# Node stage of a graph-network kernel: one input summed by a transfer, ScalarE's round reordered

## The chip, the cores and the metric

One Trainium2 chip, one of its cores. The metric is the device time of one execution in microseconds (us). A core has TensorE (PE: matmuls, and weight loads as PEld), VectorE (DVE), ScalarE (ACT), GpSimd (POOL) and SyncE (SP). Each has an instruction queue of its own, worked off in order; semaphores order them among each other. SP, ACT and POOL issue transfers (DMA) between the main memory and the on-chip memory.

## The reference, cut to what matters

The program first spreads node features over a graph ten times, then runs one graph-network layer, each with a residual and a layer norm. The change touches only the last stage, the node network:

```python
h_nodes = _mlp(nodes, self_layers)
messages = _mlp(msg_in, msg_layers)
aggr = jax.ops.segment_sum(messages, r, num_segments=N_NODES)
return _mlp(h_nodes + eps * h_nodes + aggr, node_layers)
```

where `_mlp` does, for each of its two layers, `x = _layernorm(jax.nn.relu(x @ W + b), g, beta)`. The program's last line is a layer norm over `x` plus this result.

There are 50,000 nodes of 64 features, and the two layers of the network have 128 and 64. All of it is fp32.

## The kernel before

The nodes lie as 128 partitions x 392 columns x 64 features. The node stage is the last of the program and takes them in 49 rounds of 8 columns (two halves of 4): 128 x 512 elements per op on DVE. The four parts of a node's input lie in main memory: `aggr_src[0]` and `aggr_src[1]` (two tables of the message sums), `node_sums` (the other part of these sums) and `self_out` (the self network's output, with 1 + eps in it).

Every engine has a function `node_round(r, b)` (b = r mod 2, the buffer), in which the steps of several rounds are interleaved by hand: while round r's inputs are transposed, round r-1 is in its second layer, r-2 in the first part of its norm, r-3 in the second, and r-4 in the final norm. Rounds 0 to 8 are written out, 9 to 48 are a loop, and four more let the pipeline run empty. The order of the calls in these functions is the order in each engine's queue.

The inputs. SP loads `aggr_src[0]` into `e_agg[b]` (L589), `node_sums` into `e_sum[b]` and `self_out` into `e_self[b]` (L591), once the adds of round r-2 have freed the buffers (semaphore `e_step`). POOL (L786, `second_sums`) waits until `e_agg[b]` is loaded and lets a transfer add `aggr_src[1]` onto it. DVE (`node_inputs`) then adds `e_sum` and `e_agg` (L1538) and that and `e_self` (L1544). SP also loads the residual `x1` (L596) and stores the output (L601, L605).

The steps named below, with the line of before:

| engine | step | line |
|---|---|---|
| DVE | `node_inputs(r)`: two adds | L1538, L1544 |
| DVE | `hidden_var(r-2)` (from ACT's mean squares), two halves; `hidden_var_0` | L1332, L1339 |
| DVE | `u_vars(r-3)`: sum over the squares; `final_vars(r-4)` | L1371, L1568 |
| DVE | inverses of three roots: `u_rs`, `hidden_rs`, `final_rs` | L1376, L1344, L1573 |
| DVE | `norm`, `scale_hidden` (two halves), `gain`, `add_c0`, `bias` | L1382, L1350, L1387, L1355, L1392 |
| DVE | `residual`, `u_sums`, `final_sums`, `u_centre`, `final_centre`, `final_norm` | L1551, L1360, L1556, L1365, L1561, L1580 |
| ACT | `mean_squares(r-2)`, two halves | L917 |
| ACT | `transposed_rows(r)`: copy of PE's transposes out of PSUM | L900 |
| ACT | roots: `u_dev(r-3)`, `hidden_dev(r-2)`, `final_dev(r-4)` | L940, L923, L996 |
| ACT | `relu(r-2)`, between DVE's `add_c0` and `u_sums` | L928 |
| ACT | first layer's relu `hidden(r)` and its `squares`, two halves each | L906, L911 |
| ACT | `u_squares(r-2)`, `final_squares(r-3)` | L934, L989 |
| PE | transposes of r; second layer of r-1 (L1756); first layer of r; means of the squares of r-1 (L1765) | L1732, L1744 |

PE also runs matmuls whose result nobody reads (L1749) between those of the second layer and of the means.

## Time and profile before

| | |
|---|---|
| median of 3 runs | 7679.11 us (7678.23 to 7688.36) |
| profiled execution | 7685.0 us, its span from the first to the last instruction 7683.2 us |
| DVE busy in the span | 4866.2 us (63%) |
| POOL | 5373.5 us (70%) |
| PE | 3085.7 us (40%) |
| ACT | 1224.5 us (16%) |
| node stage, first add of round 0 to that of round 48 | 7126.78 to 7641.93 us |

The shares of the whole span are averages over stages with different limits: most of the span belongs to the graph passes and the message and self networks ahead, which the change leaves alone. What bounds the node stage is read from its own stretch. "Idle before" is the time in which an engine stood still ahead of an instruction, with what released it. Ops that follow each other on an engine overlap a little, so starts are a better measure of what an op costs than durations. The granted clock is given as a share of TensorE's full 2.4 GHz.

### The profile page before, as it was taken

How to read it: one execution, taken by the hardware profiler on the slowest of the kernel's cores; microseconds unless marked ns; L12 is line 12 of the kernel's file. 1: busy time of each engine (PE TensorE's matmuls, PEld its weight loads, DVE VectorE, ACT ScalarE, POOL GpSimd, SP SyncE). 2: the span in 40 equal slices, each digit the busy share in tenths (PEclk: the TensorE clock that was granted, in tenths of full speed). 3: DMA queues.
4: the chain of work that ended last, by engine and by line, in shares of the span. 5: the costliest groups of instructions: out<-in, count | busy, mean ns of one | idle time of the engine just before them, and what ended most of it. 6: DMA issues, size and time to landing. Idle time of an engine off the chain costs nothing. (4 is left out here: it accounts for less than half of the span.)

```text
span 7683.2 us, 113838 instructions
## 1 busy us (share of the span) xinstructions
PE 3085.7 (40%) x14164; PEld 2224.7 (29%) x14164; DVE 4866.2 (63%) x14883; ACT 1224.5 (16%) x3141; POOL 5373.5 (70%) x5181
## 2 busy tenths in 40 slices
PE   6653301111111111111111112138777775788776
PEld 1110001111111111111111111127666664666666
DVE  8966645545445455444554555668888886777798
ACT  0000000000000000000000001224444443444444
POOL 7777777777777777777777777767888887776000
PEclk7655555555555555555555555556666666777787
DMA  4433233333333343343333344544444443554554
GB/s 129 142 98 68 60 64 81 87 76 81 78 85 81 78 85 83 75 85 78 81 85 77 81 91 95 102 97 77 77 78 78 78 77 59 133 135 117 145 142 118
DMA packets 1240097, 697.98 MB, mean 91 GB/s; under 512 B 836746, under 2 KB 1101930, under 8 KB 1239268
## 3 DMA queue, kind: packets, MB, share of 16 engines
q0 software_dynamic: 215680, 193.40, 17.9%
q1 hardware_dynamic: 576559, 340.12, 15.3%
q10 hardware_dynamic: 447478, 161.13, 8.9%
q14 instruction: 354, 2.90, 0.1%
q8 instruction: 26, 0.43, 0.0%
HBM read 409.09 MB, written 304.10 MB: 93 GB/s over the span
## 5 line engine op out<-in xcount | busy, mean ns | idle before, releaser
L689 POOL DMA_INDIRECT got<-run_sums,idx x3528 | 3376.7, 957 | 1096.9 <-issue 1078.6
L1252 DVE TENSOR_TENSOR got<-got,weight 128x256 f32<-128x256 f32 x882 | 376.2, 427 | 1471.8 <-DMA got<-run_sums,idx 1470.4
L1168 DVE SCALAR_TENSOR_TENSOR sums<-sums,same,got 128x64 f32<-128x64 f32 x3528 | 1008.5, 286 | 397.6 <-DVE got L1254 39.4
L1681 PE MATMUL ps<-first_row_t 128*128 128x64 f32 x784 | 270.2, 448 | 1670.4 <-DVE first_row_t L1147 1662.3
L876 ACT ACTIVATE late<-sums,end 128x64 f32<-128x64 f32 x392 | 104.2, 336 | 4924.0 <-DVE sums L1168 4924.0
L1681 PE MATMUL ps<-late,first_row_t 128*128 128x64 f32 x784 | 270.0, 448 | 1299.6 <-DVE first_row_t L1147 1295.9
L758 POOL DMA_INDIRECT aggr_src<-xw,m_add x392 | 652.5, 1665 | 141.4 <-issue 88.5
L1681 PEld LDWEIGHTS ps<-first_row_t 128*128 128x128 f32 x784 | 196.5, 311 | 1744.1 <-DVE first_row_t L1147 1735.8
L1749 PE MATMUL ps<-lo_iota,hi_iota 128*128 128x392 f16 x1568 | 596.0, 389 | 0.0
L1681 PEld LDWEIGHTS ps<-late,first_row_t 128*128 128x128 f32 x784 | 196.4, 311 | 1373.2 <-DVE first_row_t L1147 1369.3
L1765 PEld LDWEIGHTS ps<-mean_h,xw 128*128 128x128 f32 x3136 | 552.4, 239 | 2.1 <-issue 2.0
L748 POOL DMA_INDIRECT xw<-run_sums,m_src x392 | 439.7, 1122 | 143.8 <-issue 118.1
L778 POOL DMA_INDIRECT xw<-totals,e_idx x392 | 439.6, 1121 | 127.4 <-issue 115.8
L1765 PE MATMUL ps<-mean_h,xw 128*128 128x1 f32 x3136 | 507.2, 261 | 0.0
L682 POOL DMA_INDIRECT got<-in_x,first_row_t x392 | 399.5, 1019 | 137.8 <-issue 117.0
L1254 DVE TENSOR_TENSOR got<-got,xw 128x256 f32<-128x256 f32 x882 | 375.5, 426 | 118.5 <-DVE got L1252 6.7
L786 POOL DMA_DIRECT2D xw<-aggr_src x49 | 41.9, 855 | 515.7 <-DMA xw<-aggr_src 504.9
L1744 PE MATMUL ps<-xw,w_msg 96*128 96x512 f32 x392 | 283.7, 863 | 196.4 <-DVE xw L1350 193.1
L1645 PE MATMUL ps<-row_table,late 128*128 128x392 f16 x392 | 189.5, 483 | 376.6 <-DVE late L1117 370.2
L1749 PEld LDWEIGHTS ps<-lo_iota,hi_iota 128*128 128x128 f16 x1568 | 305.1, 195 | 87.8 <-issue 87.8
L1155 DVE SCALAR_TENSOR_TENSOR step_sum<-step_sum,step_keep,ps 128x64 f32<-128x64 f32 x784 | 219.7, 280 | 147.7 <-PE ps L1681 85.4
L1756 PE MATMUL ps<-wc_msg,xw 128*128 128x65 f32 x1568 | 233.0, 312 | 68.1 <-ACT xw L906 68.1
(250 smaller groups left out, 7535.3 us busy)
## 6 DMA issues: line engine op xcount, KB each, us to landing
run_sums<-sums SPq DMA_DIRECT2D x882, 128.0 KB, 2.3
got<-run_sums,idx POOLq DMA_INDIRECT x3528
step_dst<-dst_vals ACTq DMA_DIRECT2D x392, 64.0 KB
late<-dst_vals ACTq DMA_DIRECT2D x392, 64.0 KB
dst_x<-step_sum ACTq DMA_DIRECT2D x784, 32.0 KB
aggr_src<-zeros ACTq DMA_DIRECT2D x28, 896.0 KB
totals<-xw SPq DMA_DIRECT2D x196, 128.0 KB, 2.2
src_x<-got SPq DMA_DIRECT2D x14, 896.0 KB, 3.8
```

Of the source, the lines that this page charges most:

```text
L682: pool.indirect_dma_start(got[g % 2][:, t, :], None, A["x"][:, :], OFF(ap=first_row_t[:, g * U + t:g * U + t + 1], axis=0)).then_inc(gathe ...
L689: pool.indirect_dma_start(got[b][:, t, :], None, table, OFF(ap=idx[b][:, t:t + 1], axis=0)).then_inc(gathered[b][t // CH], 16)
L748: pool.indirect_dma_start(x_in[b][:, t, :], None, run_sums[LAST][:, :], OFF(ap=m_src[b][:, t:t + 1], axis=0)).then_inc(m_got[b], 16)
L758: pool.indirect_dma_start(aggr_src[t % 2][:, :], OFF(ap=m_add[o][:, t:t + 1], axis=0), dsum[o][:, t, :], None, compute_op=ALU.add).then_in ...
L778: pool.indirect_dma_start(e_got[b][:, t, :], None, totals[:, :], OFF(ap=e_idx[b][:, t:t + 1], axis=0)).then_inc(e_gathered[b], 16)
L1168: V.scalar_tensor_tensor(sums[b][:, t, :], prev, same[:, ds(g * U + t, 1)], rows_s[:, t - c * CH, :], ALU.mult, ALU.add).then_inc(scanned, 1)
L1252: V.tensor_tensor(rows_c, rows_c, bc(step_weight[:, at], D), ALU.mult).then_inc(scaled, 1)
L1254: V.tensor_tensor(rows_c, rows_c, xw[:, at, :], ALU.add).then_inc(scaled, 1)
L1681: M(ps_step[h % 2], step_hot[h % 2], step_x[h], start=True, stop=True).then_inc(step_mm, 1)
L1744: M(bank(s, b)[:, :], weights, rows_t, start=True, stop=True).then_inc(h_done, 1)
L1749: M(ps[7][:, 0:T], hi_iota[:, :], lo_iota[:, :], start=True, stop=True)
L1765: ins = M(output(s, b)[:, t, D + 1:D + 2], sq[b][s][:, t * P:(t + 1) * P], mean_h[:, :], start=True, stop=True)
```

## The change

Three edits, all in the node stage. First, `e_self` and its load on SP go. POOL's step (`add_inputs`) waits until its transfer of `aggr_src[1]` has landed, and then lets a second transfer add `self_out` onto the same buffer; DVE adds once, `e_sum` and `e_agg`, after both. Second, ACT's round gets another order: the mean squares and all three roots first, then the copy of the transposed rows, the first layer's squares (now of round r-1), the relu, the two other squares, and the first layer's relu last. Third, DVE's round takes `u_vars` ahead of `hidden_var`, and `norm` ahead of `hidden_rs`. PE waits for one add of a round in place of two. The diff's pieces are those of SP, POOL, ACT, and DVE's `node_inputs` and `node_round`.

```diff
             def node_round(r, b):
                 if live(r, NROUNDS):
                     if later(r, 2):
-                        sp.wait_ge(e_step, 2 * (r - 1))
+                        sp.wait_ge(e_step, r - 1)
                     sp.dma_start(e_agg[b], agg_g[0][:, nodes(r), :]).then_inc(self_loaded[b], 16)
-                    for t, a in ((e_sum, nsum_g), (e_self, self_g)):
-                        sp.dma_start(t[b], a[:, nodes(r), :]).then_inc(e_loaded[b], 16)
+                    sp.dma_start(e_sum[b], nsum_g[:, nodes(r), :]).then_inc(e_loaded[b], 16)
...
-            def second_sums(r, b):
+            def add_inputs(r, b):
                 pool.wait_ge(self_loaded[b], 16 * ((NROUNDS + 1 - b) // 2) + 8 * (r - b + 2))
                 passed()
                 pool.dma_start(e_agg[b], agg_g[1][:, nodes(r), :], accum_op=ALU.add).then_inc(e_added[b], 16)
+                pool.wait_ge(e_added[b], 16 * (r - b + 1))
+                passed()
+                pool.dma_start(e_agg[b], self_g[:, nodes(r), :], accum_op=ALU.add).then_inc(e_added[b], 16)
...
             def node_round(r, b):
                 mean_squares(NODE, r - 2, b)
-                transposed_rows(NODE, r)
                 u_dev(NODE, r - 3)
                 hidden_dev(NODE, r - 2)
+                final_dev(r - 4)
+                transposed_rows(NODE, r)
+                squares(NODE, r - 1, 1 - b)
                 relu(NODE, r - 2, b)
-                final_dev(r - 4)
-                hidden(NODE, r, b)
-                squares(NODE, r, b)
                 u_squares(NODE, r - 2, b)
                 final_squares(r - 3, 1 - b)
+                hidden(NODE, r, b)
...
             def node_inputs(r, b):
                 if live(r, NROUNDS):
-                    dve.wait_ge(e_loaded[b], 16 * (r - b + 2))
-                    dve.wait_ge(e_added[b], 8 * (r - b + 2))
-                    V.tensor_tensor(e_sum[b], e_sum[b], e_agg[b], ALU.add).then_inc(e_step, 1)
+                    dve.wait_ge(e_loaded[b], 8 * (r - b + 2))
+                    dve.wait_ge(e_added[b], 16 * (r - b + 2))
...
-                    dve.wait_ge(e_step, 2 * r + 1)
-                    V.tensor_tensor(e_x[b], e_sum[b], e_self[b], ALU.add).then_inc(e_step, 1)
+                    V.tensor_tensor(e_x[b], e_sum[b], e_agg[b], ALU.add).then_inc(e_step, 1)
...
             def node_round(r, b):
                 o = 1 - b
                 node_inputs(r, b)
+                u_vars(NODE, r - 3, o)
                 hidden_var(NODE, r - 2, b)
-                u_vars(NODE, r - 3, o)
                 hidden_var_0(NODE, r - 2)
                 final_vars(r - 4, b)
                 u_rs(NODE, r - 3)
+                norm(NODE, r - 3, o, e_y[o], lambda: None)
                 hidden_rs(NODE, r - 2)
-                norm(NODE, r - 3, o, e_y[o], lambda: None)
                 scale_hidden(NODE, r - 2, b)
```

On ACT the change stands as follows in a round that is written out (round 5). Each row is a line, an operation, its operands and the semaphores that it waits for; nearly all tiles of the stage lie in one buffer, `xw`, so go by the lines. Before:

```order
L917 ACTIVATE xw<-ps 128x4 [waits v1_ready,q_done] x2
L900 ACTIVATE xw<-ps 128x512 [waits h_done,t_done]
L940 ACTIVATE xw<-xw,eps_mlp 128x8 [waits rs2_ready,var_ready]
L923 ACTIVATE xw<-xw,eps_mlp 128x8 [waits rs_ready,v1c_ready]
L928 ACTIVATE xw<-xw 128x512 [waits u_ready]
L996 ACTIVATE xw<-xw,eps_out 128x8 [waits f_norm]
L906 ACTIVATE xw<-ps,cols_node 128x512 [waits q_done,h_done] x2
L911 ACTIVATE xw<-xw 128x512 [waits ht_ready] x2
L934 ACTIVATE xw<-xw 128x512 [waits var_ready,centred]
L989 ACTIVATE xw<-xw 128x512 [waits f_norm,f_row]
```

The same round on ACT in the changed kernel, where the lines of ACT's functions are two higher (L919 is L917 of before):

```order
L919 ACTIVATE xw<-ps 128x4 [waits v1_ready,q_done] x2
L942 ACTIVATE xw<-xw,eps_mlp 128x8 [waits rs2_ready,var_ready]
L925 ACTIVATE xw<-xw,eps_mlp 128x8 [waits rs_ready,v1c_ready]
L998 ACTIVATE xw<-xw,eps_out 128x8 [waits f_norm]
L902 ACTIVATE xw<-ps 128x512 [waits h_done,t_done]
L913 ACTIVATE xw<-xw 128x512 [waits ht_ready] x2
L930 ACTIVATE xw<-xw 128x512 [waits u_ready]
L936 ACTIVATE xw<-xw 128x512 [waits var_ready,centred]
L991 ACTIVATE xw<-xw 128x512 [waits f_norm,f_row]
L908 ACTIVATE xw<-ps,cols_node 128x512 [waits q_done,h_done] x2
```

The copy (L900, now L902) has moved behind the three roots, the pair of first-layer activations (L906, now L908) from the middle to the end, right ahead of the next round's mean squares.

DVE's round from its inputs to `scale_hidden`, before (round 8, written out too):

```order
L1538 TENSOR_TENSOR xw<-xw 128x512 [waits e_added0,e_loaded0]
L1544 TENSOR_TENSOR xw<-xw 128x512 [waits e_step,t_done]
L1332 SCALAR_TENSOR_TENSOR xw<-xw,ps 128x4 [waits msq_ready] x2
L1371 TENSOR_REDUCE xw<-xw 128x8 [waits sd2_ready,usq_ready]
L1339 TENSOR_SCALAR xw<-xw 128x8 [waits sd_ready,v1_ready]
L1568 TENSOR_REDUCE xw<-xw 128x8 [waits f_sd,f_sq]
L1376 RECIPROCAL xw<-xw 128x8 [waits sd2_ready]
L1344 RECIPROCAL xw<-xw 128x8 [waits sd_ready]
L1382 TENSOR_TENSOR xw<-xw 128x512 [waits rs2_ready]
L1350 TENSOR_TENSOR xw<-ps,xw 128x4x64 [waits normed,rs_ready] x2
```

The same stretch on DVE in the changed kernel (L1334 is L1332 of before, and so on; L1567 is L1568):

```order
L1544 TENSOR_TENSOR xw<-xw 128x512 [waits t_done,e_added0,e_loaded0]
L1373 TENSOR_REDUCE xw<-xw 128x8 [waits sd2_ready,usq_ready]
L1334 SCALAR_TENSOR_TENSOR xw<-xw,ps 128x4 [waits msq_ready] x2
L1341 TENSOR_SCALAR xw<-xw 128x8 [waits sd_ready,v1_ready]
L1567 TENSOR_REDUCE xw<-xw 128x8 [waits f_sd,f_sq]
L1378 RECIPROCAL xw<-xw 128x8 [waits sd2_ready]
L1384 TENSOR_TENSOR xw<-xw 128x512 [waits rs2_ready]
L1346 RECIPROCAL xw<-xw 128x8 [waits sd_ready]
L1352 TENSOR_TENSOR xw<-ps,xw 128x4x64 [waits normed,rs_ready] x2
```

One add is gone; the sum over the squares has moved ahead of the two halves of `hidden_var`, and the second reciprocal behind `norm`, so that three results are now used by the instruction that follows.

## Rows read from the trace of the kernel before

**Rows 1.** Stage table, steady rounds: stretch, length, busy PE, PEld, DVE, ACT, POOL, granted clock, DMA share, GB/s.
```profile
7167.35:7641.93 474.58, 371.10 (x2409) 324.23 (x2409) 427.68 (x947) 229.54 (x561) 35.77 (x42) 0.81 0.53 140
```

**Rows 2.** DVE in order of time, first add of rounds 5 and 48: start, length.
```profile
7167.35 0.69 DVE L1538 TENSOR_TENSOR xw<-xw 128x512 f32<-128x512 f32 x1
...
7641.93 0.68 DVE L1538 TENSOR_TENSOR xw<-xw 128x512 f32<-128x512 f32 x1
```

**Rows 3.** Waits from 7190 to 7620: total us, times, longest.
```profile
ACT xw L928 <- DVE xw L1355: 112.1, 39, 2.9
...
DVE xw L1376 <- ACT xw L940: 27.6, 39, 0.9
...
DVE xw L1573 <- ACT xw L996: 13.5, 39, 0.3
```

**Rows 4.** DVE in order of time, a steady round; in brackets idle time before and releaser.
```profile
7310.88 0.69 DVE L1538 TENSOR_TENSOR xw<-xw 128x512 f32<-128x512 f32 x1
7311.60 0.69 DVE L1544 TENSOR_TENSOR xw<-xw 128x512 f32<-128x512 f32 x1
7312.21 0.22 DVE L1332 SCALAR_TENSOR_TENSOR xw<-xw,ps 128x4 f32<-128x4 f32 x2
7312.35 0.68 DVE L1371 TENSOR_REDUCE xw<-xw 128x8 f32<-128x512 f32 x1
...
7314.59 0.20 DVE L1376 RECIPROCAL xw<-xw 128x8 f32<-128x8 f32 x1 [0.90 <-ACT xw L940]
...
7314.90 0.69 DVE L1382 TENSOR_TENSOR xw<-xw 128x512 f32<-128x512 f32 x1
```

**Rows 5.** ACT in order of time, around the same round.
```profile
7307.05 1.25 ACT L906 ACTIVATE xw<-ps,cols_node 128x512 f32<-128x512 f32 x2
...
7310.48 0.63 ACT L989 ACTIVATE xw<-xw 128x512 f32<-128x512 f32 x1
7311.01 0.22 ACT L917 ACTIVATE xw<-ps 128x4 f32<-128x4 f32 x2
7313.70 0.60 ACT L900 ACTIVATE xw<-ps 128x512 f32<-128x512 f32 x1 [2.47 <-PE ps L1732]
7314.20 0.29 ACT L940 ACTIVATE xw<-xw,eps_mlp 128x8 f32<-128x8 f32 x1
```

**Rows 6.** DVE at the end of the self stage, results used at once.
```profile
7088.25 0.23 DVE L1332 SCALAR_TENSOR_TENSOR xw<-xw,ps 128x4 f32<-128x4 f32 x2 [1.22 <-ACT xw L917]
7088.57 0.17 DVE L1339 TENSOR_SCALAR xw<-xw 128x8 f32<-128x8 f32 x1
...
7112.71 0.20 DVE L1376 RECIPROCAL xw<-xw 128x8 f32<-128x8 f32 x1 [0.49 <-ACT xw L940]
7113.00 0.69 DVE L1382 TENSOR_TENSOR xw<-xw 128x512 f32<-128x512 f32 x1
```

**Rows 7.** Input transfers: SP's load, POOL's add, and all 49 adds' us to landing.
```profile
7313.11 0.38 SPq L589 DMA_DIRECT2D xw<-aggr_src  x1
...
7316.46 0.85 POOL L786 DMA_DIRECT2D xw<-aggr_src  x1 [9.69 <-DMA xw<-aggr_src]
...
DMA to landing us min/median/max: 3.9/4.1/6.4
```

**Rows 8.** DMA queues from 7190 to 7620: packets, MB, share of 16 engines.
```profile
q1 hardware_dynamic: 28676, 51.10, 37.9%
q0 software_dynamic: 5616, 10.23, 16.2%
```

**Rows 9.** PE in order of time: the transposes of three rounds that follow each other.
```profile
7301.65 0.65 PE L1732 MATMUL ps<-ident,xw 128*128 128x128 f32 x4 [1.36 <-DVE xw L1544]
...
7312.43 1.11 PE L1732 MATMUL ps<-ident,xw 128*128 128x128 f32 x4 [3.71 <-DVE xw L1544]
...
7323.63 0.58 PE L1732 MATMUL ps<-ident,xw 128*128 128x128 f32 x3 [2.03 <-DVE xw L1544]
```

**Rows 10.** DVE in order of time, the first add of round 2.
```profile
7138.00 0.69 DVE L1538 TENSOR_TENSOR xw<-xw 128x512 f32<-128x512 f32 x1 [8.32 <-DMA xw<-aggr_src]
```

More of the change, by code:

```diff
@@ L227, in build_program @@
         used[0] = 0
-        e_sum, e_self, e_x1, e_sq, e_out = ([carve(NS * Q, D) for _ in range(2)] for _ in range(5))
+        e_sum, e_x1, e_sq, e_out = ([carve(NS * Q, D) for _ in range(2)] for _ in range(4))
         used[0] = max(used[0], for_messages)
@@ L786, in second_sums @@
                 pool.dma_start(e_agg[b], agg_g[1][:, nodes(r), :], accum_op=ALU.add).then_inc(e_added[b], 16)
[L788 removed]
+                pool.wait_ge(e_added[b], 16 * (r - b + 1))
+                passed()
+                pool.dma_start(e_agg[b], self_g[:, nodes(r), :], accum_op=ALU.add).then_inc(e_added[b], 16)
+            rounds(pool, NROUNDS, LEAD_N, 0, add_inputs)
         @program.scalar
```

5 lines of the change are left out of this document (2 added, 3 removed).

## The prediction

> **What bounds the kernel now.** I read the stage table first. In the steady part of the node stage [rows 1] VectorE (DVE) is busy 427.7 of 474.6 us, TensorE (PE) 371.1, ScalarE (ACT) 229.5, GpSimd (POOL) 35.8: DVE sets the pace, and what counts is its work per round plus the time in which it stands still. The starts of its first instruction [rows 2] give the length of a round: round 5 begins at 7167.35 and round 48 at 7641.93, so 474.58 / 43 = 11.04 us. The list of waits [rows 3] then says what DVE stands still for: in 39 rounds 27.6 us for the square root that L1376 inverts (0.71 us a round) and 13.5 us for the one that L1573 inverts (0.35). Nothing in the stage waits for the inputs of a round.
>
> One round in order of time shows why. DVE [rows 4] starts its sum over the squares (L1371) at 7312.35 and wants the root two full ops and a few short ones later, at about 7313.6; it gets it at 7314.59. ACT [rows 5] could have taken the root soon after the sum, but L900, the copy of the transposed rows, stands ahead of it in ACT's order, and L900 had waited 2.47 us for PE; the root (L940) started at 7314.20. PE was late because its transposes follow the inputs and then ran slowly: after 3.71 us of idle time the four transposes took 1.11 us, where a round earlier, after 1.36 us, they took 0.65 [rows 9]: the granted clock had fallen. The second wait is of the same kind: the last root (L996) stands behind the relu (L928), which waits for DVE's L1355, 112.1 us in 39 rounds [rows 3].
>
> **The change, part by part.** All terms are from start to start on DVE; ops of 512 elements last 0.69 us and overlap the next by 0.08, so they cost 0.61 (L1544 to L1332 in [rows 4]).
>
> *Removed: one add.* L1538 to L1544 takes 0.72 us [rows 4] (the second add needs the first). 0.72 a round.
>
> *Removed: both waits for roots.* With the three roots ahead of the copy, the root for L1376 can follow its sum at once, while DVE still has L1332 (twice), L1339 and L1568 to do before it asks; the last root is done before the relu begins. A wait costs its idle time and the lost overlap: 0.71 + 0.08 = 0.79 and 0.35 + 0.08 = 0.43. Together 1.22 a round.
>
> *Added on DVE: results used at once.* Before, L1371 stood between L1332 and L1339, and L1332 cost 0.14 (7312.21 to 7312.35). Now L1339 follows directly, which takes 0.32 in [rows 6] (7088.25 to 7088.57): +0.18. Before, L1376 to L1382, with the other reciprocal between, took 0.31 [rows 4]. Now a reciprocal is twice followed at once by its user, 0.29 each by L1376 to L1382 in [rows 6]: 0.58, +0.27.
>
> *Added: a wait for the mean squares (L917).* The two relu activations of the first layer (L906) now come last in ACT's round, between the final squares (L989) and the next round's L917, on which DVE's L1332 waits. L917 followed L989 by 0.53 us [rows 5], at 7311.01, which is 0.13 after the round's first add at 7310.88 [rows 4]. The pair takes 1.25 [rows 5], so L917 would start about 1.3 after the round's start and its first half would be there at about 1.5. DVE now reaches L1332 after two full ops, at 0.61 + 0.60 = 1.21. So it waits about 0.3. No row shows this pairing. It can be nothing, if the pair starts earlier than I think; from above I bound it by 0.79, the stall that it replaces. I take 0.3, nearest to the rows.
>
> *Moved and covered.* The squares of the first layer (L911, two) now run a round later, in ACT's wait for L1355 ahead of the relu: that wait is 112.1 / 39 = 2.9 us a round [rows 3], and two activations of this size take 1.25 [rows 5]. PE needs them only after its second layer and first layer, and TensorE's order isn't changed. If that cover failed, the relu would start late, and DVE has three ops (L1392, L1573, L1551; 1.3 us) before it asks for it.
>
> *Moved and covered: the self output.* SP issues one load less (its queue then holds two loads, the x1 load and the stores), and POOL issues a second accumulating transfer after waiting for the first to land. In steady rounds SP's first load went out 2.2 us after the round's start (7313.11 against 7310.88), POOL's add 3.35 later (7316.46), and it landed in 4.1 us, at most 6.4 [rows 7]. With L for a landing and 0.7 us for POOL to answer one (an estimate, part of those 3.35), the inputs of a round are complete 2.2 + 3.35 + L + 0.7 + L after the round two before it began: 14.5 us at L = 4.1, 19.1 at 6.4. Two rounds of 9.85 are 19.7. So it stays hidden, with 5.2 us to spare at the median and 0.6 at the maximum. Behind POOL's new wait stands only the next round's first add, which isn't due until a round later.
>
> *Start of the stage.* Here nothing hides the second transfer. Round 2, like round 0, waited for its inputs before (DVE began it at 7138.00 after 8.32 us of waiting [rows 10]). Round 0 is late by 0.7 + L, 4.8 to 7.1; round 1's first add stands on POOL behind round 0's wait, so round 2 may be about 8 late. After that the shorter rounds win some back, as the next ones aren't full and DVE must wait for inputs anyway. I take 4 us lost by round 5, between 0 and 12.
>
> **Sum.** Per round 0.72 + 1.22 - 0.18 - 0.27 - 0.30 = 1.19, so 9.85 us. For rounds 5 to 48, 44 x 1.19 = 52; less 4 at the start: 48 us. The last partial rounds I leave at nothing. The profiled execution took 7685.0 (span 7683.2), 5.9 above the median of the three runs (7679.11); so 7637 for it, and 7631 for the median. Bounds: the wait for L917 at 0 and at 0.79 gives 1.49 and 0.70 a round, 66 and 31 us; with the start at 0 and 12: 66 to 19 us gained, 7613 to 7660.
>
> **A transfer rule weighed.** In the steady window the plain loads and stores of SP filled 37.9% of the 16 DMA engines, and POOL's adds 16.2%, for a fifth of the bytes [rows 8]: per byte an add occupies them twice as long. Five of the six transfers of a round are plain, so one costs 7.6%, and exchanging one for an add takes 54% to 63%, or 70% at the shorter round. The Trainium skill, in "DMA: Bandwidth & Descriptors" (section "Issuing engines are not separate DMA queues"), says that transfers from all queues run on the same 16 engines and interleave; by that rule POOL's second add is not free because it left SP's queue, and landings stretch. The two shares add up in this trace (54.1% together, 0.53 in the stage table), which agrees. What it would make of the time is the first rival.
>
> **The rivals.**
> *Inputs late (the other side).* The round can't be shorter than (6.25 + 2L) / 2. It binds above L = 6.7, eats the gain at L = 7.9, and beyond that the kernel is slower: at L = 9 a round is 12.1, 1.1 x 44 + 8 = 56 us slower, 7735. For it: 70% DMA occupancy, and the landing of 6.4 in the trace. Against it: the median of 4.1 at 54%. At L = 7.3 the gain is 0.6 x 44 - 8 = 18 us.
> *PE becomes the bound.* ACT's first layer waits for PE at the end of ACT's round, so a slow PE would now hold L917 and DVE. A PE round with a slow beginning took 9.17 us [rows 9] (7312.43 to 7323.63, less 2.03 of idle time), 0.7 below my round. The granted clock was 0.81 of 2.4 GHz on average [rows 1]; if it fell to about 0.67, the PE round would be 9.17 x 0.81 / 0.67 = 11.1 and the gain gone; at 1.2 GHz throughout it would be near 15, some 160 us slower (7840). Against it: PE's idle time per round shrinks, and the clock fell after idle time.
> *The stall only changes its place.* If L1332 waits for L917 about as long as L1376 did for its root, and more dependent pairs cost 0.3, what is left is near 0.4 x 44, some 10 to 19 us: 7660 to 7669.
>
> **Chances.** Forecast (19 to 66 us gained) 0.77; stall moved 0.11; inputs late 0.07; PE 0.05. A measurement of this kernel can tell about 0.2% (15 us) from no change. Of these cases faster holds the first, half or more of the second (0.08) and 0.03 of the others: 0.88. Unchanged: 0.03 + 0.03 = 0.06. Slower: 0.06 from inputs and PE. The range takes the forecast's own bounds, 7613 to 7660, with some room below for the waits' share: 7607 to 7661.
>
> **What would show it.** L1538 gone and DVE's first op of a round followed by the sum over squares in 0.61; no wait of DVE for the roots; a new wait of about 0.3 for L917's activations; rounds of 9.85 from round 5 on; POOL with two adds a round and DVE never waiting for them after round 4; round 0 some 6 us later. Wrong it is if DVE's first op waits for a transfer in steady rounds, if the wait for the mean squares is near 0.8, if a new wait stands before L1360 (the relu late because of the squares), or if the granted clock drops below 0.7.

## The result, and the profile after

The changed kernel takes 7648.27 us (median of 5 runs, 7644.59 to 7657.32) against 7685.48 for the kernel before on the same chip (5 runs, 7678.23 to 7693.38): a ratio of 0.9952, 95% interval 0.994 to 0.9963, some 37 us. That is faster by more than 0.2% and inside the forecast range, but 17 us above the forecast time; 6 of these are the kernel before itself, which the forecast took at 7679.11. The profiled execution took 7647.47 us with a span of 7645.8, 37.4 less than the span of before.

In the changed kernel's lines the helpers of ScalarE (ACT) and VectorE (DVE) stand two lower, L1332 is now L1334 and L1371 is L1373, and the node stage's own one higher, L1568 is L1567. The first instruction of a round is now L1544.

**Where the 37 us came from.** DVE in order of time, the first add of rounds 5 and 48 (start, length), which answers to [rows 2]:

```profile
7171.49 0.68 DVE L1544 TENSOR_TENSOR xw<-xw 128x512 f32<-128x512 f32 x1
...
7605.67 0.69 DVE L1544 TENSOR_TENSOR xw<-xw 128x512 f32<-128x512 f32 x1
```

Rounds 5 to 48 take 434.18 us instead of 474.58, 40.4 less: 10.10 a round where 11.04 stood, and 9.85 was forecast. Round 5 begins 4.1 later than before, and what follows round 48 is 1.1 shorter: 4.1 - 40.4 - 1.1 = -37.4. The starts in between show something that the mean hides. Rounds 5 to 8, which DVE has written out in its program, take 9.74, 9.76, 9.75 and 9.86 us, less than the forecast. From round 9 on DVE runs a loop of two rounds a turn, and these rounds take 10.05 and 10.20 in turn, to the end.

The stage table of that stretch (length, busy PE, PEld, DVE, ACT, POOL, granted clock, DMA share, GB/s), which answers to [rows 1]:

```profile
7171.49:7605.67 434.18, 361.12 (x2408) 313.81 (x2408) 408.79 (x904) 235.32 (x560) 71.94 (x85) 0.85 0.67 154
```

DVE is now busy for 94% of it, 90% before. GpSimd (POOL) holds twice as many instructions, and the granted clock is no lower than the 0.81 of before.

The list of waits from 7190 to 7590 (total us, times, longest), which answers to [rows 3]:

```profile
DVE xw L1341 <- DVE xw L1334: 7.4, 38, 0.2
DVE xw L1334 <- ACT xw L919: 6.6, 37, 0.2
...
ACT xw L936 <- DVE xw L1367: 103.9, 40, 2.7
ACT xw L930 <- DVE xw L1357: 47.2, 39, 1.4
```

Both waits for roots are gone. DVE waits for the mean squares (L919), 0.18 us at a time, and 0.19 for its own L1334: the clamp L1341 stands directly behind the instruction whose result it takes. On ACT, the wait ahead of the relu (L930) fell from 2.9 us a round to 1.2, because the copy of the transposed rows and the first layer's squares now lie in it. No engine waits for a transfer on the path.

One looped round on DVE in order of time, which answers to [rows 4]:

```profile
7251.07 0.68 DVE L1544 TENSOR_TENSOR xw<-xw 128x512 f32<-128x512 f32 x1
7251.67 0.68 DVE L1373 TENSOR_REDUCE xw<-xw 128x8 f32<-128x512 f32 x1
7252.51 0.26 DVE L1334 SCALAR_TENSOR_TENSOR xw<-xw,ps 128x4 f32<-128x4 f32 x2 [0.16 <-ACT xw L919]
7252.97 0.17 DVE L1341 TENSOR_SCALAR xw<-xw 128x8 f32<-128x8 f32 x1 [0.19 <-DVE xw L1334]
7253.16 0.69 DVE L1567 TENSOR_REDUCE xw<-xw 128x8 f32<-128x512 f32 x1
...
7254.67 0.20 DVE L1346 RECIPROCAL xw<-xw 128x8 f32<-128x8 f32 x1
7254.99 0.76 DVE L1352 TENSOR_TENSOR xw<-ps,xw 128x256 f32<-128x256 f32 x2
```

And the same instructions in round 6, one of those written out:

```profile
7182.63 0.23 DVE L1334 SCALAR_TENSOR_TENSOR xw<-xw,ps 128x4 f32<-128x4 f32 x2
7182.95 0.17 DVE L1341 TENSOR_SCALAR xw<-xw 128x8 f32<-128x8 f32 x1
7183.05 0.69 DVE L1567 TENSOR_REDUCE xw<-xw 128x8 f32<-128x512 f32 x1
...
7184.56 0.20 DVE L1346 RECIPROCAL xw<-xw 128x8 f32<-128x8 f32 x1
7184.80 0.76 DVE L1352 TENSOR_TENSOR xw<-ps,xw 128x256 f32<-128x256 f32 x2
```

The reader is to compare starts. From the hidden variance L1334 to its clamp L1341 it is 0.46 us in the loop and 0.32 written out; from the clamp to L1567 0.19 against 0.10; from the reciprocal L1346 to its user L1352 0.32 against 0.24. The 0.32 of the written-out round is what [rows 6] gave and the forecast used.

ACT in order of time around the looped round, which answers to [rows 5]:

```profile
7250.65 0.61 ACT L991 ACTIVATE xw<-xw 128x512 f32<-128x512 f32 x1
7251.17 1.25 ACT L908 ACTIVATE xw<-ps,cols_node 128x512 f32<-128x512 f32 x2
7252.31 0.23 ACT L919 ACTIVATE xw<-ps 128x4 f32<-128x4 f32 x2
7252.52 0.30 ACT L942 ACTIVATE xw<-xw,eps_mlp 128x8 f32<-128x8 f32 x1
...
7254.21 0.60 ACT L902 ACTIVATE xw<-ps 128x512 f32<-128x512 f32 x1
7254.70 1.14 ACT L913 ACTIVATE xw<-xw 128x512 f32<-128x512 f32 x2
7257.04 0.63 ACT L930 ACTIVATE xw<-xw 128x512 f32<-128x512 f32 x1 [1.20 <-DVE xw L1357]
```

The first layer's pair (L908) starts with the round, the mean squares (L919) follow 1.24 us into it, and DVE's L1334 begins 1.44 in: the forecast had 1.3 and 1.5.

**The transfers.** SP's load of one round, POOL's two adds on it, and at the end the landings of all 49 second adds, which answer to [rows 7]:

```profile
7304.03 0.38 SPq L589 DMA_DIRECT2D xw<-aggr_src  x1
...
7308.38 0.86 POOL L785 DMA_DIRECT2D xw<-aggr_src  x1 [4.60 <-DMA xw<-aggr_src]
7313.53 0.85 POOL L788 DMA_DIRECT2D xw<-self_out  x1 [4.29 <-DMA xw<-aggr_src]
...
DMA to landing us min/median/max: 3.9/4.8/5.2
```

The round two before began at 7301.78. The load goes out 2.25 us later, the first add 4.35 behind it, the second 5.15 behind that, and with the median of 4.8 it lands at 7318.3; the round that needs it begins at 7322.05. It is hidden with 3.7 us to spare, where the forecast had 5.2. The DMA queues from 7250 to 7590 (packets, MB, share of the 16 engines), which answer to [rows 8]:

```profile
q0 software_dynamic: 9789, 17.83, 34.1%
q1 hardware_dynamic: 19863, 35.21, 33.8%
```

Together 67.9%, where 54.1% stood before and up to 70% was expected. POOL's queue carries half of the bytes of SP's and fills as much, so an accumulating transfer still occupies the engines for twice the time per byte. Landings did stretch: SP's first load from a median of 2.7 us (7190 to 7590, before) to 3.7, the first add from 4.0 to 4.3. This used up part of the room, not the gain. The Trainium skill's "DMA: Bandwidth & Descriptors" (section "Issuing engines are not separate DMA queues") has the rule weighed ahead, that transfers of all issuing engines run on the same 16 DMA engines and interleave; the longer landings agree with it.

### The profile page after: what moved, and what is told of

The parts are those of the page before. It is cut to its first block and busy times, and to the rows that moved or that the text cites. A ratio compares the mean times of both kernels' runs of the same rounds, so it can differ in the third digit from the quotient of the medians.

```text
span 7645.8 us, 113809 instructions
## 1 busy us (share of the span) xinstructions
PE 3125.9 (41%) x14164; PEld 2259.6 (30%) x14164; DVE 4845.5 (63%) x14834; ACT 1232.0 (16%) x3141; POOL 5417.4 (71%) x5230
## 5 line engine op out<-in xcount | busy, mean ns | idle before, releaser
L1755 PE MATMUL ps<-wc_msg,xw 128*128 128x65 f32 x1568 | 273.6, 348 | 55.3 <-ACT xw L908 55.3
L1755 PEld LDWEIGHTS ps<-wc_msg,xw 128*128 128x128 f32 x1568 | 269.2, 267 | 70.6 <-ACT xw L908 70.6
```

What stands on the lines that cost most here:

```text
L1755: M(output(s, b)[:, t, 0:D + 1], ht[b][s][:, t * P:(t + 1) * P], wc[m][:, :], start=True, stop=True)
```

## The table that the experiments answer to

From DVE in order of time I took, for rounds 13 to 43, the mean time from the start of each instruction to the start of the next, before and after. The terms of the forecast stand beside it (us per round):

| DVE instructions, lines of before | before | after | change | forecast |
|---|---|---|---|---|
| first adds (L1538, L1544) | 1.33 | 0.60 | -0.73 | -0.72 |
| sum of squares, variance, clamp (L1371, L1332, L1339) | 0.81 | 1.46 | +0.65 | +0.30 +0.18 |
| output's sum of squares with the wait behind it (L1568) | 1.39 | 0.60 | -0.79 | -0.79 |
| two reciprocals and their users (L1376, L1344, L1382, L1350) | 1.58 | 1.90 | +0.32 | +0.27 |
| the beta op with the wait behind it (L1392) | 1.04 | 0.60 | -0.44 | -0.43 |
| last reciprocal and residual (L1573, L1551) | 0.70 | 0.78 | +0.08 | 0 |
| whole round | 11.04 | 10.13 | -0.91 | -1.19 |

What was removed is right in every row. What was added is 1.05 us instead of 0.75: of that the wait for the mean squares is 0.26 (from L1373 to L1334 0.86, where 0.60 is the op alone), as forecast; the rest, instructions that use a result at once and those right behind them, costs 0.79 instead of 0.45.

**Theory:** in the loop such an instruction carries more than the dependence itself. The program's instructions on DVE show it; first the clamp in the loop of the changed kernel, then in that of the experiment "fewer waits" below, then in a written-out round of the changed kernel:

```
4488 L366 REGISTER_ALU [waits v1_ready]
4489 L1341 TENSOR_SCALAR xw<-xw 128x8 [waits sd_ready]

4487 L1342 TENSOR_SCALAR xw<-xw 128x8 [waits v1_ready]

4384 L1341 TENSOR_SCALAR xw<-xw 128x8 [waits sd_ready,v1_ready]
```

Written out, both semaphores are waited for in one step directly ahead of the clamp, and no register instruction stands there. In the loop one of the two, the one that comes late, is waited for by a register instruction ahead of it, and only then does the clamp get its turn. **Rival:** rounds 5 to 8 are short because the pipeline is still filling, and the looped rounds are longer for transfers, stores or the clock.

## The experiments

A "looped round" is the mean over rounds 9 to 46 unless said otherwise, in the profiled execution. In these executions round 0 began anywhere from 7123.9 to 7142.9 us, also where nothing ahead of it differs, so the round is a sharper measure than the whole time. Intervals are of the ratio to the kernel before on the same chip.

| kernel | time, us | ratio to before | looped round, us |
|---|---|---|---|
| before | | | 11.04 |
| changed | 7648.27 | 0.994 to 0.9963 | 10.13 |
| transfer only | 7653.18 | 0.9947 to 0.9974 | 10.25 |
| order only | 7661.61 | 0.9964 to 0.9984 | 10.55 |
| VectorE's order of before | 7653.86 | 0.995 to 0.9977 | 10.18 |
| first layer back | 7648.71 | 0.9945 to 0.9972 | 9.73 and 10.75 |
| VectorE written out | 7639.15, one run | | 9.83 in rounds 9 to 28 |
| fewer waits | 7640.85 | 0.9923 to 0.9956 | 9.90 |
| means first | 7638.57 | 0.9915 to 0.9948 | 9.86 |
| third transfer | 7760.49, one run | | 12.15 |
| start pair | 7647.16, one run | | 10.13 |
| three edits | 7637.70 | 0.9919 to 0.995 | 9.68 |
| three edits, spread | 7630.50 | 0.9915 to 0.9942 | 9.63 |
| three edits, norm between | 7623.88 | 0.9902 to 0.9929 | 9.52 |

### The two halves: transfer only, order only

The changed kernel with ACT's and DVE's node rounds in the order of before:

```diff
                 mean_squares(NODE, r - 2, b)
+                transposed_rows(NODE, r)
                 u_dev(NODE, r - 3)
...
-                u_vars(NODE, r - 3, o)
                 hidden_var(NODE, r - 2, b)
+                u_vars(NODE, r - 3, o)
...
```

> The self output is added by the second accumulating transfer and VectorE makes one add per round, as in the changed kernel; ScalarE and VectorE keep the order of before in their node rounds. Main theory: one add of 0.72 us goes from each round and the two root waits (27.6 and 13.5 us in 7167.35:7641.93) stay about as they are, so a round takes 11.04 - 0.72 = 10.3 us, rounds 5 to 48 win 0.72 x 43 = 31, the start loses the same 4 us as in the changed kernel, and the run is some 27 us below before (22 to 30). Rival, the roots swallow it: ScalarE's round has no place for its roots any earlier, so that the two waits on VectorE grow by what the add gave back, the round stays above 10.7 and the run is less than 15 us below before.

The kernel before with the two orders of the changed one:

```diff
-                transposed_rows(NODE, r)
                 u_dev(NODE, r - 3)
                 hidden_dev(NODE, r - 2)
...
-                hidden(NODE, r, b)
-                squares(NODE, r, b)
+                squares(NODE, r - 1, 1 - b)
...
```

> Both adds, their loads and the single accumulating transfer of before stay; ScalarE and VectorE have the orders of the changed kernel. Main theory: the two root waits go, the wait for the mean squares does not come up because the second add holds VectorE back by 0.72 us (it reaches that instruction later than ScalarE delivers, 1.9 us into the round against 1.5), and the results that are used at once cost 0.45 us in the loop rounds; the round is that of the changed kernel, 10.1, plus the add of 0.72 less the wait of 0.2 to 0.27, so 10.55 to 10.65 us; nothing is lost at the start; 16 to 23 us below before. Rival, the two parts need each other: the order alone gives less than 10 us. If the gains of this kernel and of the one with the transfer alone add up to clearly more than the 37 us of the changed kernel, what they share is the wait for the mean squares.

Measured: 10.25 and 10.55 us per looped round, 33 and 24 us below before, each a little more than its main theory had. The transfer alone wins 0.79 of a round and the order alone 0.49; together they win 0.91, so the order adds only 0.12 to the transfer. DVE's waits with the transfer alone (7215 to 7595; total us, times, longest) are these:

```profile
DVE xw L1378 <- ACT xw L942: 17.8, 24, 0.9
DVE xw L1572 <- ACT xw L998: 12.8, 37, 0.3
```

With one add less, the inputs reach PE 0.7 us earlier in a round, and in every other round the root (L942) is no longer late: 24 waits in 37 rounds. So the transfer had already taken part of what the order removes, and the order's own price, the wait for the mean squares and results used at once, comes on top. With the order alone that wait does not exist, because the second add holds DVE back. The table adds up: beside the transfer the order takes 1.0 us of waits out of a round and puts 0.9 back.

### VectorE's order

```diff
-                u_vars(NODE, r - 3, o)
                 hidden_var(NODE, r - 2, b)
+                u_vars(NODE, r - 3, o)
...
-                norm(NODE, r - 3, o, e_y[o], lambda: None)
                 hidden_rs(NODE, r - 2)
+                norm(NODE, r - 3, o, e_y[o], lambda: None)
```

> The changed kernel, with VectorE's node round in the order of before (hidden variance ahead of the second layer's variances, reciprocal of the hidden roots ahead of the second norm); ScalarE keeps the new order. Main theory: VectorE now waits for the mean squares about 0.9 us at the round's second instruction, but the instruction behind it no longer stands directly behind the one that it needs, so that 0.3 to 0.6 us of dependent gaps go; the round comes out within 0.15 us of the changed kernel's 10.1, and the time within 6 us of it: VectorE's new order is worth next to nothing. Rival, the order matters as the forecast took it: the wait is added in full and the gaps stay, 0.5 us or more per round slower, 20 us or more above the changed kernel.

Measured: 10.18 us a round, 0.05 above the changed kernel, so DVE's new order is worth next to nothing, as the main theory had it. DVE now stands 28.7 us in 37 rounds for the mean squares (L919), 0.78 each, but no instruction uses a result at once: the clamp costs 0.07 instead of 0.15, and the two reciprocals and their users take 1.58 instead of 1.90. What the changed order wins in waiting it pays in dependence.

### The pair on ScalarE: back in its place, or behind the mean squares

Back between the relu and the second layer's squares:

```diff
-                squares(NODE, r - 1, 1 - b)
                 relu(NODE, r - 2, b)
+                hidden(NODE, r, b)
+                squares(NODE, r, b)
                 u_squares(NODE, r - 2, b)
                 final_squares(r - 3, 1 - b)
-                hidden(NODE, r, b)
```

> The changed kernel, with the first layer's pair and its squares put back to where before had them on ScalarE, between the relu and the second layer's squares; the roots stay first. Main theory (the wait for the mean squares comes from the pair being last in ScalarE's round): that wait of 6.6 us over 37 rounds goes, with what it drags behind it up to 0.27 us per round, and ScalarE's second-layer squares still land before VectorE asks for them; the round comes to 9.85 to 10.0 and the time 5 to 12 us below the changed kernel. Rival, first layer last was needed: the second-layer squares come late, VectorE's second instruction of the next round waits for them, the round is 10.4 us or more and the time 12 us or more above the changed kernel.

Measured: both, in turn: rounds of 9.73 and of 10.75, a mean of 10.25 and the time of the changed kernel. The stage table by round (columns as above), and from 7215 to 7595 DVE's wait and ACT's:

```profile
7309.27:7320.03 10.76, 8.11 (x65) 6.86 (x63) 9.55 (x22) 7.10 (x17) 1.70 (x2) 0.99 0.74 169
7320.03:7329.77 9.74, 8.92 (x50) 7.88 (x51) 9.32 (x23) 4.01 (x11) 1.70 (x2) 0.66 0.62 145
```

```profile
DVE xw L1373 <- ACT xw L936: 13.7, 18, 0.9
...
ACT xw L908 <- PE ps L1743: 36.8, 19, 2.1
```

TensorE (PE) sets the two turns. Its transposes of the round that begins at 7320.03 come after 2.67 us of idle time and take 1.11, at a granted clock of 0.50, the lower level of 1.2 GHz, and that level holds until about 7327. So that round's first layer is ready late, ACT's pair waits some 2 us for it, the second layer's squares (L936) follow late, and DVE waits for them at the beginning of the next round, which is the long one. That one's transposes come without idle time ahead and take 0.66, and nothing else in it is late.

The changed kernel falls into the same pattern for part of the stage. PE in order of time, the transposes of one round before it and of two within:

```profile
7302.61 0.65 PE L1731 MATMUL ps<-ident,xw 128*128 128x128 f32 x4 [1.67 <-DVE xw L1544]
...
7383.65 1.11 PE L1731 MATMUL ps<-ident,xw 128*128 128x128 f32 x4 [2.67 <-DVE xw L1544]
7393.70 0.66 PE L1731 MATMUL ps<-ident,xw 128*128 128x128 f32 x4 [0.63 <-DVE xw L1544]
```

The idle time ahead does not settle it alone: at 7363.39 the transposes took 0.65 after the same 2.67 us. But the changed kernel's rounds there are 10.05 and 10.20 like all others. With the pair last, a late first layer delays nothing that DVE needs soon: putting it there made the round independent of PE's clock, and the wait for the mean squares is the price.

That price can be had back without the rest:

```diff
-                mean_squares(NODE, r - 2, b)
                 u_dev(NODE, r - 3)
...
                 final_squares(r - 3, 1 - b)
+                mean_squares(NODE, r - 1, 1 - b)
                 hidden(NODE, r, b)
```

> The changed kernel; ScalarE's mean squares stand one round earlier, ahead of the first layer's pair instead of behind it. Putting the pair back between the relu and the second layer's squares gave rounds of 9.73 and 10.75 in turn: in the turn at the lower clock the pair came 2 us late and the squares behind it. Here the pair stays last, and only the mean squares pass it. Main theory (the wait for the mean squares is a matter of the pair ahead of them): VectorE's wait of 0.2 goes in both turns, the looped round is 9.85 to 9.95, the time 7 to 10 us below the changed kernel. Rival (at the lower clock TensorE's means are not done when ScalarE asks for them, so ScalarE stands, the pair is late and the next round's transposed rows with it): one turn in two is as before or longer, and the gain is under 4 us or a loss.

Measured: 9.86 us a round and 7638.57 us. The wait for the mean squares is gone from DVE's list; L1373 to L1334 takes 0.60 instead of 0.86. ACT now waits nine times for PE's means from 7215 to 7595, as the rival had it (4.4 us in all), and four rounds take 10.0 to 10.3. So the term of 0.3 in the forecast was this wait and was placed rightly.

### The loop: VectorE written out, fewer waits

```diff
-            rounds(dve, NROUNDS, LEAD_N, N_TAIL, node_round)
+            rounds(dve, NROUNDS, 29, N_TAIL, node_round)
```

> The changed kernel; VectorE's node rounds 9 to 28 are written out like rounds 0 to 8, the loop of two rounds a turn begins after them; the other engines keep their loops. In the changed kernel the written-out rounds 5 to 8 take 9.75 us and the looped ones 10.05 and 10.20 in turn. Main theory (the loop computes what each instruction waits for in register instructions, and where an instruction stands directly behind the one it needs these no longer hide): rounds 9 to 28 take 9.75 to 9.85, the looped rounds after them 10.13 as before, the time is 6 to 8 us below the changed kernel. Rival (rounds 5 to 8 are short because the pipeline is still filling, and the stores and the clock lengthen the later ones): rounds 9 to 28 take 10.1, and the time is the same.

Measured: rounds 9 to 28 take 9.83 us (9.76 to 9.84, one of 10.18), rounds 29 to 46 take 10.13. The length of a round changes where DVE's loop begins, 20 rounds later than in the changed kernel, while transfers, stores and the other engines' loops are the same: the rival falls.

```diff
                 for m, n in both(net, x):
                     dve.wait_ge(v1_ready, n)
-                    wait_old(dve, sd_ready, since(net, x, n, 1))
+                    if net is not NODE:
+                        wait_old(dve, sd_ready, since(net, x, n, 1))
                     V.tensor_scalar(v1c, v1, 0.0, None, ALU.max).then_inc(v1c_ready, NS)
...
```

> The changed kernel without four waits of VectorE in the node rounds that its own earlier waits already imply: the clamp of the hidden variances no longer waits also for the last root, nor the second layer's sums of squares for theirs, nor the hidden scale for the norm of two rounds before, nor the output's sums of squares for the last output root. Every dependency still has a wait. Main theory (register instructions ahead of instructions that stand directly behind what they need): the gap from the hidden variance to its clamp falls from 0.45 towards the 0.32 of the written-out rounds, that from the reciprocal to the hidden scale from 0.32 towards 0.23, the looped round comes to 9.8 to 10.0, and the time is 5 to 12 us below the changed kernel. Rival (the gaps are the answer time of VectorE's own semaphore, and the looped rounds are longer for another cause): 10.1 and no change of more than 3 us.

The same was done at the second layer's sums, the hidden scale and the output's sums. Measured: 9.90 us a round, 7640.85 us. One looped round on DVE:

```profile
7251.44 0.26 DVE L1334 SCALAR_TENSOR_TENSOR xw<-xw,ps 128x4 f32<-128x4 f32 x2 [0.17 <-ACT xw L919]
7251.80 0.17 DVE L1342 TENSOR_SCALAR xw<-xw 128x8 f32<-128x8 f32 x1
...
7253.43 0.20 DVE L1347 RECIPROCAL xw<-xw 128x8 f32<-128x8 f32 x1
7253.66 0.76 DVE L1354 TENSOR_TENSOR xw<-ps,xw 128x256 f32<-128x256 f32 x2
```

The clamp (here L1342) follows at 0.36 instead of 0.46, the hidden scale at 0.23 instead of 0.32. Where an instruction waits on one semaphore only, no register instruction stands ahead of it, and it costs in the loop nearly what it costs written out. Both experiments together make the theory shown: they take 0.30 and 0.23 us out of a looped round.

The changed kernel's own trace shows it once more, in the two rounds of a turn. In the program, register instructions stand ahead of L1567 and of the residual L1550 in the first round of a turn (shown above, from 7251.07) and not in the second, the one that follows it:

```profile
7263.20 0.17 DVE L1341 TENSOR_SCALAR xw<-xw 128x8 f32<-128x8 f32 x1 [0.19 <-DVE xw L1334]
7263.31 0.69 DVE L1567 TENSOR_REDUCE xw<-xw 128x8 f32<-128x512 f32 x1
```

From the clamp L1341 to L1567 it is 0.19 us in the first round and 0.11 here; from the last reciprocal L1572 to L1550 it is 0.22 (7257.46 to 7257.68) and 0.11 (7267.61 to 7267.72). In the mean of rounds 13 to 43 these two places are 0.09 and 0.10 us apart (L1373 takes back 0.03), which is the difference between the rounds of 10.20 and of 10.05. In each of these places, as at the clamp and the hidden scale, the register instruction stands behind a short op and costs about 0.1 us.

The Trainium skill, in "Perfetto Trace Analysis" (section "Identifying Dependency Chains"), says that an instruction which waits on several engines may have extra instructions inserted ahead of it that carry the additional wait conditions. The listing above agrees, with a register instruction as the one that carries the wait.

### How much room the second transfer had

A third accumulating transfer adds the self output a second time, so this kernel's result is not the reference's:

```diff
-                pool.wait_ge(e_added[b], 16 * (r - b + 1))
+                pool.wait_ge(e_added[b], 24 * (r - b) + 16)
+                passed()
+                pool.dma_start(e_agg[b], self_g[:, nodes(r), :], accum_op=ALU.add).then_inc(e_added[b], 16)
+                pool.wait_ge(e_added[b], 24 * (r - b) + 32)
                 passed()
...
-                    dve.wait_ge(e_added[b], 16 * (r - b + 2))
+                    dve.wait_ge(e_added[b], 24 * (r - b + 2))
...
```

> The changed kernel with a third accumulating transfer per round: the self output is added twice, which changes the node inputs. It measures how much room the second one had. In the changed kernel one round's inputs are in some 3.7 us ahead of the instruction that takes them, two rounds after the buffer came free. Main theory (the second transfer is hidden with 3.7 us to spare): a third one of 4.8 to 5.2 us, with its issue behind it, takes the room and 1.1 to 1.5 us more per two rounds, VectorE's first instruction of a round waits for the transfer, and the round is 10.7 to 11.0 us. Rival (far more room, since transfers of two rounds overlap): still 10.1 and no wait. Other rival (no room at all, the transfers already set the looped round): 12.5 us or more, a full transfer per two rounds added.

Measured: 12.15 us a round, 7760.49 us, between the main theory (10.7 to 11.0) and the second rival (12.5 or more): none had its size. DVE's first instruction (here L1547) waits 1.5 to 2.7 us in each steady round for the transfer. POOL in order of time (its third add is L791) shows why:

```profile
7322.19 0.85 POOL L788 DMA_DIRECT2D xw<-self_out  x1 [5.84 <-DMA xw<-aggr_src]
7326.77 0.85 POOL L791 DMA_DIRECT2D xw<-self_out  x1 [3.74 <-DMA xw<-self_out]
7327.79 0.85 POOL L785 DMA_DIRECT2D xw<-aggr_src  x1 [0.16 <-issue]
7334.45 0.85 POOL L788 DMA_DIRECT2D xw<-self_out  x1 [5.82 <-DMA xw<-aggr_src]
```

I had reckoned with the time from a free buffer to its last add, two rounds long. But the adds of all rounds stand in one queue on POOL, and the second and the third each wait there for the landing of the one ahead. From one L788 to the next it is 4.58 to the third add, 1.02 to the next round's first and 6.66 from there, 12.26 us together, with no wait but for those landings: that is the round. With two adds the same way is 5.15 and 1.0, some 6.2 us and far below 10.1. So the second transfer is hidden by both measures, and a third, issued this way, can't be. What the buffer's own chain would have done was not told apart by this run.

### The start of the stage

```diff
...
+            for b in range(2):
+                first_add(b, b)
+            for b in range(2):
+                second_add(b, b)
+            rounds(pool, NROUNDS, LEAD_N, 0, add_inputs, start=2)
```

> The changed kernel; on GpSimd the first accumulating transfers of rounds 0 and 1 are issued one behind the other, and the second ones of both rounds behind them, instead of round by round. Main theory (the start loses its 4 us because the second round's first transfer stands in GpSimd's queue behind the wait of the first round's second one): rounds 1 to 4 come some 3 to 5 us earlier, the way from round 0 to round 5 falls from 41.7 to 37 to 39 us, the looped rounds are unchanged at 10.1, and the time is 3 to 5 us below the changed kernel. Rival (at the start the transfers crowd each other, so their order does not matter): 41 to 42 us, no change.

Measured: from round 0 to round 5 41.6 us, as in the changed kernel: the rival. Round 1 came 4.1 us earlier, but round 2 a little later (its waits: 11.81 us for the second transfer):

```profile
7131.84 0.69 DVE L1554 TENSOR_TENSOR xw<-xw 128x512 f32<-128x512 f32 x1 [1.64 <-DMA xw<-self_out]
7144.35 0.69 DVE L1554 TENSOR_TENSOR xw<-xw 128x512 f32<-128x512 f32 x1 [11.81 <-DMA xw<-self_out]
```

Round 2 takes the buffers that round 0 frees, and load, first add and second add need 14 to 15 us from then on: 13.95 in the changed kernel, 14.83 here, 14.5 in the forecast. At the start, with short rounds, that chain binds whatever stands in POOL's queue. The rival's reason, crowding, is in it too: from the first add of round 2 to the second it took 6.4 us here and 5.1 in the changed kernel.

Against the kernel before, it is round 0 that comes late. DVE's wait ahead of its first add, before and in the changed kernel:

```profile
7126.78 0.69 DVE L1538 TENSOR_TENSOR xw<-xw 128x512 f32<-128x512 f32 x1 [11.50 <-DMA xw<-aggr_src]
7129.79 0.69 DVE L1544 TENSOR_TENSOR xw<-xw 128x512 f32<-128x512 f32 x1 [14.24 <-DMA xw<-self_out]
```

The second transfer makes this wait 2.7 us longer, not the 4.8 to 7.1 of the forecast. The forecast added a whole landing to the old one, but the old one was itself slow: with three loads a round beside it the add took 6.0 us from its issue to DVE's start (7120.75 to 7126.78); in the changed kernel, with two, it was 4.7 us from the first add's issue to the second's (7120.99 to 7125.71). That the third load slowed it is a reading of these two rows, not shown.

### Versions that beat both

Fewer waits, means first and the start pair together:

> Three edits to the changed kernel together: without VectorE's four implied waits (alone: 10.13 to 9.90 per looped round), mean squares ahead of the first layer's pair on ScalarE (alone: 9.86), and the first transfers of rounds 0 and 1 issued together at the start. Main theory (the two gains are two different gaps on VectorE and add): 9.63 to 9.70 per looped round, the start 3 to 5 us shorter, 20 to 26 us below the changed kernel and 57 to 63 below before. Rival (they are one gap, seen from two sides): 9.86 to 9.9, 12 to 16 us below the changed kernel.

Measured: 9.68 us per looped round as the main theory had it, so the two gaps are two and add up; but the start won nothing, and the time missed: the median, 7637.70, is 45 us below before where 57 to 63 were expected, and hardly lower than each of the two other edits gave alone (7640.85 and 7638.57). Rounds 5 to 48 took 416.08 us against 434.18 in the changed kernel; round 0 of this profiled execution began 8.6 us later.

```diff
-                hidden_var_0(NODE, r - 2)
                 final_vars(r - 4, b)
+                hidden_var_0(NODE, r - 2)
                 u_rs(NODE, r - 3)
-                norm(NODE, r - 3, o, e_y[o], lambda: None)
                 hidden_rs(NODE, r - 2)
+                norm(NODE, r - 3, o, e_y[o], lambda: None)
```

> The kernel with the three edits, and on VectorE no instruction directly behind the one whose result it uses: the output's sums of squares go between the hidden variances and their clamp, and the reciprocal of the hidden roots goes ahead of the second norm, so that the norm lies between it and the hidden scale. Main theory (what is left of VectorE's idle time in a round is those two places, 0.2 and 0.1 us): 9.35 to 9.45 per looped round, 9 to 13 us below the kernel with the three edits alone, some 70 below before. Rival (the clamp now comes 0.6 us later, ScalarE's hidden roots with it, and the reciprocal, one place earlier, waits for them): 9.6 or more, no gain or a loss.

Measured: 9.63 a round, 7630.50 us: hardly the 9.4 of the main theory, and the rival's mechanism is in the rows, a new wait for the hidden root:

```profile
7258.28 0.19 DVE L1391 RECIPROCAL xw<-xw 128x8 f32<-128x8 f32 x1
7258.86 0.20 DVE L1357 RECIPROCAL xw<-xw 128x8 f32<-128x8 f32 x1 [0.38 <-ACT xw L935]
```

So the last run keeps the clamp early and moves only the norm:

```diff
                 u_rs(NODE, r - 3)
-                norm(NODE, r - 3, o, e_y[o], lambda: None)
                 hidden_rs(NODE, r - 2)
+                norm(NODE, r - 3, o, e_y[o], lambda: None)
```

> The kernel with the three edits and only the second half of the spreading: on VectorE the reciprocal of the hidden roots ahead of the second norm, and the clamp of the hidden variances back directly behind them. With both halves the looped rounds took 9.63 instead of 9.68, and VectorE stood 0.4 us in most rounds at the reciprocal of the hidden roots, which wait for the clamp. Main theory (the late clamp is what spoilt that kernel; the reciprocal's new place costs nothing when the clamp comes early): no wait there, the three instructions take 0.92 instead of 1.14 us, 9.45 to 9.50 per looped round, 6 to 10 us below the kernel with the three edits. Rival (ScalarE's hidden root is not done in time either way, 0.8 us after the clamp): VectorE waits there again, 9.6 to 9.7 and no gain.

Measured: 7623.88 us (5 runs, 7617.99 to 7631.06), ratio 0.9915, interval 0.9902 to 0.9929, against 0.994 to 0.9963 for the changed kernel: 24 us below its median. That wait is gone:

```profile
7250.84 0.19 DVE L1391 RECIPROCAL xw<-xw 128x8 f32<-128x8 f32 x1
7250.95 0.15 DVE L1357 RECIPROCAL xw<-xw 128x8 f32<-128x8 f32 x1
7251.13 0.69 DVE L1397 TENSOR_TENSOR xw<-xw 128x512 f32<-128x512 f32 x1
```

Most rounds take 9.29 and 9.42 us, 9 of 38 take 9.7 to 10.2, and the mean is 9.52, a little over the expected 9.50. In those, ACT waits up to 1.0 us for PE's means, and the roots behind them are late: the price of "means first", which was higher the shorter the round (from 7215 to 7595 4.4 us in all at 9.86, 5.3 at 9.68 and 8.0 here).

## Why the prediction was right, and where it was not

- **What bounds.** DVE set the pace before and does after; no wait for inputs came into the steady rounds, and PE didn't become the bound (busy 361 of 434 us, granted clock 0.85).
- **Removed: one add, both root waits.** 0.72 and 1.22 forecast, 0.73 and 1.23 measured. But the two weren't independent: the transfer alone already frees every other round of its late root (0.79 instead of 0.72), and the order is then worth 0.12, not the 0.47 that the terms for it (1.22 less 0.75) gave. The sum of both was not affected by that.
- **Added: the wait for the mean squares.** 0.30 forecast, 0.26 measured, for the reason given; ACT's L919 starts 1.24 us into the round, forecast 1.3.
- **Added on DVE: results used at once.** This is the step that failed: 0.45 forecast, 0.79 measured. The prices of [rows 6] came from the end of the self stage, which is written out, as rounds 5 to 8 are; there they hold: in rounds 9 to 28 of "VectorE written out" the same rows of the table add 0.49. 40 of the 49 node rounds run in a loop, where a second semaphore is waited for by a register instruction ahead. Before, these instructions lay beside other work; behind the instruction they depend on they are in the open. Of what is missing, 0.13 lies between the hidden variance and its clamp and 0.05 at the two reciprocals; 0.08 right behind the clamp and 0.07 at the last reciprocal are places that the forecast put at nothing. 0.28 x 40 = 11 us is the shortfall of the profiled span (37 instead of 48).
- **Moved and covered: squares, self output.** Both hidden as forecast. The room of the transfer was 3.7 us and not 5.2, since the landings stretched, the load's by 1.0 us and the adds' by 0.2 and 0.7. The sentence that POOL's new wait delays nothing but the next round's first add was right for two adds, and the third showed where that ends.
- **Start.** 4 us forecast, and round 5 began 4.1 later, but that they agree is in part luck. Round 0's inputs cost 2.7 more, not some 6; from round 0 to round 5 it is 41.70 us where the kernel before took 40.57, 1.1 more; and 0.3 lies ahead of the stage. The order shortens that stretch by itself: 37.64 us with the order alone, so beside it the transfer costs 4.1 there, beside the old order (42.37 with the transfer alone) 1.8. In this stretch the cause is the chain of three transfers behind a freed buffer, and not, as forecast, also the queue on POOL.
- **The rivals.** Inputs late: not seen (L is 4.3 and 4.8, it binds at 6.7). PE as the bound: not in the changed kernel, but "first layer back" shows what a slow PE can do, 1 us in every other round. The stall only changes its place: half true; the wait for the mean squares stayed at 0.26, far from the 0.79 of the old one, but of the 1.23 us of waits that left, 1.05 came back as that wait and as dependence.

## What to carry to other kernels

Price a dependent pair from rows of the same kind of code, loop or written out: a wait that hides behind other work in one order stands in the open in the next. Before two gains are added up, look whether one of them already removes the cause of the other's wait. And drop waits that the engine's own earlier waits imply, where an instruction stands directly behind what it needs.

## What the runs showed that I had not expected

A dependent pair on VectorE cost 0.32 us written out, 0.45 in the loop with two semaphores and 0.36 in the loop with one. Written-out rounds beat looped ones by 0.3 us with nothing else changed (9.83 against 10.13). Within one loop, the two rounds of a turn differed by 0.15 us, by where register instructions stand. And with the first layer back, TensorE's granted clock fell into a pattern of two rounds, 0.66 and 0.99 in turn, with transposes of 1.11 us after 2.67 us of idle time and of 0.65 after none; it cost 1 us in every other round there and nothing in the changed kernel, by where ScalarE's wait for TensorE stood.
